# A gated cross-attention and mixture-of-experts kernel: the weighing of values in fp32 in every batch, and the context's 192 rows in chunks of 128 and 64

### What does this kernel compute?

```python
# cross-attention, gated
qp = layernorm(x) @ Wq.T                     # x: (8, 512, 256)
kp, vp = ctx @ Wk.T, ctx @ Wv.T              # ctx: (8, 512, 192)
scores = einsum('bhqd,bhkd->bhqk', qh, kh) * 64 ** -0.5
attn = softmax(scores)
x = x + tanh(g_xattn) * ((attn @ vh).merge_heads() @ Wo.T + bo)
# mixture of experts, gated
z = layernorm(x)
xf = z.reshape(4096, 256)
probs = softmax(ln(xf, router) @ router_w.T + router_b)
gates = top2(probs), divided by their sum
ys[e] = gelu(ln(xf, expert e) @ W1[e].T + B1[e]) @ W2[e].T + B2[e]
out = x + tanh(g_ffn) * sum over e of gates[:, e] * ys[e]
```

### What does the change do?

In batches 0 to 6 the turned probabilities and the values stay in fp32 and are weighed by four fp32 products per unit, as in batch 7; the low part of the turned probabilities (VectorE) and of the values is no longer made, and VectorE alone takes v out of PSUM. VectorE takes the low parts of xT and zT straight from PSUM, and ScalarE's copy of them for GpSimd goes. The chain for z's scale on GpSimd has two links in place of seven. The context lies in a chunk of 128 rows and one of 64; the 64 rows stand twice, on the lower partitions for their low part and on the upper for their high part, so that k and v take five products each in place of six (per 128 output features for k, per 128 tokens for v). A load of the context, and of Wk and Wv, is three transfers in place of one. The units in which side steps, statistics, normalisations and w1 and w2 splitting are done are moved, the early tiles are 9 in place of 7 (36 in all, as before), and two parts of the planning of the tiles stand later.

```diff
@@ -26,9 +26,9 @@
 TILE = 256
-SCALAR_HIGH = range(7)
-EARLY_TILES, SINGLE_TILES = 7, 3
-LATE_TILES, MIXED_TILES, PAIRS = 18, 7, 4
+SCALAR_HIGH = range(9)
+EARLY_TILES, SINGLE_TILES = 9, 3
+LATE_TILES, MIXED_TILES, PAIRS = 16, 7, 4
 FULL_TILES = EARLY_TILES + LATE_TILES
...
@@ -267,71 +260,57 @@
         POST = ["oT0", "oT1", "out0", "out1", "zT0", "zT1", "logits", "prefix"]
-        UNIT_OF = {"oT0": 1, "oT1": 1.5, "xT0": 2, "out0": 2.5, "xT1": 3, "out1": 3.5, "k0": 5, "k1": 6, "q0": 7, "q1": 8,
-                   "zT0": 9.5, "zT1": 10, "v0": 11, "logits": 12, "v1": 13, "prefix": 15}
+        UNIT_OF = {"oT0": 1, "oT1": 1.5, "xT0": 2, "out0": 2.5, "xT1": 3, "out1": 3.5, "k0": 4.5, "k1": 6, "q0": 7, "q1": 8,
+                   "zT0": 9.5, "zT1": 10, "v0": 10.5, "logits": 12, "v1": 13, "prefix": 14}
...
-        AT = {"ctx_high": 0, "z_norm": (7, 7, 8, 8), "gap": 15, "w1_high": (4, 5), "x_stats": (6, 7, 8, 9), "x_norm": (13, 14, 14, 15),
-              "z_stats": (3, 3, 4, 4), "o_norm": (5, 9, 14), "w1_first": (4, 5, 10, 11)}
-        LAST_O_NORM = (5, 9, 13)
-        LAST_W2_HIGH = {0: (2,), 2: (3,), 3: (4,), 4: (5,), 5: (6,), 6: (7,), 11: (8,), 12: (9,), 13: (10,), 14: (11, 12)}
-        LAST_W2_LOW = {1: (2,), 3: (3,), 4: (4,), 5: (5,), 6: (6,), 7: (7,), 12: (8,), 13: (9,), 14: (10, 11)}
-        FIRST_W2 = {13: 0, 14: 1}
+        AT = {"ctx_high": 0, "z_norm": (7, 7, 8, 8), "gap": 14, "w1_high": (6, 9), "x_stats": (4, 4, 6, 7), "x_norm": (12, 12, 13, 13),
+              "z_stats": (3, 3, 4, 4), "o_norm": (5, 9, 13), "w1_first": (5, 6, 11, 12)}
+        LAST_W2_HIGH = {0: (2,), 2: (3,), 3: (4,), 4: (5,), 5: (6,), 6: (7,), 9: (8,), 10: (9,), 11: (10,), 14: (11, 12)}
+        LAST_W2_LOW = {1: (2,), 3: (3,), 4: (4,), 5: (5,), 6: (6,), 7: (7,), 10: (8,), 11: (9,), 12: (10,), 14: (11,)}
+        FIRST_W2 = {7: 0, 9: 1}
         X_AHEAD = 2
-        ROUTE = {(12, 3): (0, 1, 2, 3), (13, 0): (4, 5), (13, 1): (6, 7), (14, 0): (8, 9), (14, 1): (10, 11)}
+        ROUTE = {(12, 3): (0, 1, 2, 3), (13, 0): (4, 5, 6, 7), (13, 1): (8, 9, 10, 11)}
...
@@ -682,7 +667,8 @@
                 pool.wait_ge(ctx_hi_done, b + 1)
-                pool.tensor_tensor(ctx_lo[0:KVP], ctx_in[0:KVP], ctx_hi[0:KVP], ALU.subtract).then_inc(ctx_lo_done, 1)
+                pool.tensor_tensor(ctx_hi[0:KV2, 1, :], ctx_in[0:KV2, 1, :], ctx_hi[0:KV2, 1, :], ALU.subtract)
+                pool.tensor_tensor(ctx_lo, ctx_in[:, 0, :], ctx_hi[:, 0, :], ALU.subtract).then_inc(ctx_lo_done, 1)
@@ -697,13 +683,8 @@
                 pool.tensor_tensor(rs[:, 8, :], mv[:, 1, :, 0], minus[:, :], ALU.mult)
-                link(z_step, c + 1, pool.tensor_scalar(rs[:, 2, :], var, LN_EPS, None, ALU.add))
-                link(z_step, c + 2, pool.tensor_tensor(rs[:, 3, :], rs[:, 2, :], half[:, :], ALU.pow))
-                link(z_step, c + 3, pool.tensor_tensor(rs[:, 4, :], rs[:, 3, :], rs[:, 3, :], ALU.mult))
-                link(z_step, c + 4, pool.tensor_tensor(rs[:, 5, :], rs[:, 4, :], var, ALU.mult))
-                link(z_step, c + 5, pool.tensor_scalar(rs[:, 5, :], rs[:, 5, :], LN2_EPS, None, ALU.add))
-                link(z_step, c + 6, pool.tensor_tensor(rs[:, 6, :], rs[:, 5, :], half[:, :], ALU.pow))
-                link(z_step, c + 7, pool.tensor_tensor(rs[:, 7, :], rs[:, 3, :], rs[:, 6, :], ALU.mult))
+                link(z_step, c + 1, pool.tensor_scalar(rs[:, 2, :], var, 1.0 + LN2_EPS, LN_EPS * LN2_EPS, ALU.mult, ALU.add))
+                link(z_step, c + 2, pool.tensor_tensor(rs[:, 7, :], rs[:, 2, :], half[:, :], ALU.pow))
                 pool.tensor_tensor(rs[:, 9, :], rs[:, 8, :], rs[:, 7, :], ALU.mult).then_inc(z_scale_ready, 1)
@@ -728,13 +709,6 @@
-            def turned_low(step):
-                dst_hi, dst_lo = {"xT": (xT_hi, xT_lo), "zT": (zrT_hi, zrT_lo)}[step.kind]
-                pool.wait_ge(turned_hi, step.k + 1)
-                pool.wait_ge(turned_copied, step.k - 1)
-                pool.tensor_tensor(dst_lo[:, step.half, :], turned[step.half], dst_hi[:, step.half, :], ALU.subtract).then_inc(turned_lo, 1)
@@ -744,38 +718,31 @@
             def batch(b, par):
-                final = b == B - 1
+                final, pieces = b == B - 1, w1_pieces(b)
                 if not final:
                     ctx_low(b + 1)
-                    if b > 1:
-                        residual(b - 1)
-                else:
+                if b > 1:
                     residual(b - 1)
+                if final:
                     scatter(b - 2, (0,))
-                for n in w1_pieces(b)[:2]:
-                    w1_scale(n, n % 2)
-                for step in steps_of(b):
-                    if step.kind == "xT":
-                        turned_low(step)
+                    scale_of_z(b - 1)
+                    scatter(b - 2, (1,))
+                    return
+                w1_scale(pieces[0], 0)
                 if b > 0:
                     scale_of_z(b - 1)
-                if final:
-                    scatter(b - 2, (1,))
-                for n in w1_pieces(b)[:2]:
+                w1_scale(pieces[1], 1)
+                w1_low(pieces[0], 0)
+                if b + X_AHEAD < B and b > 0:
+                    scale_of_x(b + X_AHEAD)
+                w1_low(pieces[1], 1)
+                for n in pieces[2:]:
+                    w1_scale(n, n % 2)
+                if b == 0:
+                    scale_of_x(X_AHEAD)
+                for n in pieces[2:]:
                     w1_low(n, n % 2)
-                if b == B - 2:
-                    pool.wait_ge(pv_mm, b * UNITS)
-                    pool.memset(v_last[:, :, :, HD:HDS], 1.0).then_inc(values_one, 1)
-                for n in w1_pieces(b)[2:]:
-                    w1_scale(n, n % 2)
-                for step in steps_of(b):
-                    if step.kind == "zT":
-                        turned_low(step)
-                if b + X_AHEAD < B:
-                    scale_of_x(b + X_AHEAD)
-                for n in w1_pieces(b)[2:]:
-                    w1_low(n, n % 2)
-                if b > 1 and not final:
+                if b > 1:
                     scatter(b - 2)
@@ -825,30 +792,20 @@
             def ctx_high(b):
-                act.wait_ge(ctx_loaded, 16 * (b + 1))
+                act.wait_ge(ctx_loaded, 48 * (b + 1))
...
                     act.wait_ge(side_mm, (b - 1) * 16 if not isinstance(b, int) else max((b - 1) * 16, 8))
-                act.activation(ctx_hi[0:KVP], ctx_in[0:KVP], ACT.Copy).then_inc(ctx_hi_done, 1)
+                act.activation(ctx_hi[:, :, :], ctx_in[:, :, :], ACT.Copy).then_inc(ctx_hi_done, 1)
...
-                if step.kind in ("out", "logits", "prefix"):
+                if step.kind in ("v", "out", "logits", "prefix"):
                     return
...
                 c, src = step.half, bank_m[step.bank]
-                if step.turned:
-                    act.activation({"xT": xT_hi, "zT": zrT_hi}[step.kind][:, c, :], src, ACT.Copy).then_inc(turned_hi, 1)
-                    if step in FIRST:
-                        return
-                    wait(act, turned_lo, step.k - 1)
-                    act.activation(turned[step.half], src, ACT.Copy).then_inc(turned_copied, 1)
-                elif step.kind in ("oT", "zT"):
-                    act.activation((oT_hi if step.kind == "oT" else zrT_hi)[:, c, :], src, ACT.Copy).then_inc(side_hi, 1)
-                elif step.kind == "v" and b == B - 1:
-                    act.activation(v_last[:, 2 * c:2 * c + 2, :, 0:HD], src.rearrange("p (j h d) -> p j h d", j=2, h=HEADS), ACT.Copy, scale=1.0 / W_SCALE).then_inc(side_hi, 1)
-                elif step.kind == "v":
-                    act.activation(v_hi[par][:, 2 * c:2 * c + 2, :, 0:HD], src.rearrange("p (j h d) -> p j h d", j=2, h=HEADS), ACT.Copy, scale=1.0 / W_SCALE).then_inc(side_hi, 1)
+                if step.kind in ("xT", "oT", "zT"):
+                    act.activation({"xT": xT_hi, "oT": oT_hi, "zT": zrT_hi}[step.kind][:, c, :], src, ACT.Copy).then_inc(side_hi, 1)
                 else:
@@ -919,7 +876,7 @@
                     wait(act, pv_mm, g - 1)
-                    act.activation(pT[t] if final else pT_hi[t], bank_t[t], ACT.Copy).then_inc(pT_hi_done, 1)
+                    act.activation(pT[t], bank_t[t], ACT.Copy).then_inc(pT_done, 1)
                     if final and u == UNITS - 1:
...
@@ -1075,21 +1033,19 @@
                         pe.wait_ge(ctx_lo_done, b + 1)
+                    cols, pairs = slice(c * P, (c + 1) * P), []
                     if kind == "q":
-                        w, a, rows = (wq_hi, wq_lo), (xT_hi, xT_lo), P
+                        for k in range(2):
+                            pairs += three(wq_hi[:, k, cols], wq_lo[:, k, cols], xT_hi[:, k, :], xT_lo[:, k, :])
                     else:
-                        w, a, rows = (wk_hi, wk_lo), (ctx_hi, ctx_lo), KVP
-                    pairs = []
-                    for k in range(2):
-                        cols = slice(c * P, (c + 1) * P)
```

(111 more changed lines are left out.)

57 lines of the change are left out of this document (21 added, 36 removed).

### Where does the old version spend its time?

One profiled execution on the slowest core, in us unless ns is written; L12 is line 12 of the kernel. 1 busy time (PEld: TensorE's weight loads), 2 busy tenths in 40 slices (PEclk: granted clock), 3 DMA queues, 4 the chain that ended last, 5 costly groups with the idle time before them and its releaser, 6 DMA issues.

```text
span 768.0 us, 22695 instructions
## 1 busy us (share of the span) xinstructions
PE 711.1 (93%) x7218; PEld 597.3 (78%) x7219; DVE 595.5 (78%) x1431; ACT 448.3 (58%) x905; POOL 369.6 (48%) x337
## 2 busy tenths in 40 slices
PE   8798989898989897888999899998999999999995
PEld 6566776767676766787888788998998899989984
DVE  6787999889898988877578877767777677777763
ACT  3687889888888886777665343344433333333321
POOL 3586547878888887434336332231330433223323
PEclk9898999999999999988999999999999999999998
DMA  8653444645454545564336422454227423222313
GB/s 230 199 144 98 111 132 123 176 124 174 122 176 114 157 106 184 187 194 162 81 54 183 73 51 48 97 140 125 44 50 254 69 42 55 45 52 41 55 16 40
DMA packets 68720, 86.92 MB, mean 113 GB/s; under 512 B 7200, under 2 KB 61728, under 8 KB 68448
## 3 DMA queue, kind: packets, MB, share of 16 engines
q1 hardware_dynamic: 55120, 67.63, 30.4%
q0 software_dynamic: 13520, 18.23, 13.7%
HBM read 44.25 MB, written 29.00 MB: 95 GB/s over the span
## 4 chain that ended last, share of the span: by engine, by line
PE 52%; POOL 16%; DVE 10%; issue 9%; ACT 8%; DMA 2%; DVEq 1%; ACTq 0%; POOLq 0%; SPq 0%
PE psum L1051 47%; POOL expert_rows L728 4%; POOL stage L717 3%; PE psum L1134 2%; ACT arena L904 2%; PE psum L1178 1%; POOL arena L685 1%; DVE arena L1547 1%; PE psum L1074 1%; POOL arena L736 1%; ACT arena L922 1%; DVE late L1701 1%; DMA out<-v_y,y_idx 1%; DVE v_z L1672 1%; DVE neg_max L1647 1%
## 5 line engine op out<-in xcount | busy, mean ns | idle before, releaser
L980 ACT ACTIVATE late<-psum,b_s 128x256 f32<-128x256 f32 (+1 forms) x320 | 124.9, 450 | 139.3 <-PE psum L1051 139.2
L1051 PE MATMUL psum<-arena,late 128*128 x1728 | 194.6, 273 | 1.0 <-DVE late L1701 0.6
L1051 PE MATMUL psum<-v_z,w_hi 128*128 128x256 f16 (+1 forms) x1248 | 186.9, 262 | 4.2 <-DVE v_z L1681 3.9
L1051 PEld LDWEIGHTS psum<-arena,late 128*128 128x128 f16 x1728 | 168.7, 98 | 21.2 <-issue 1.8
L1051 PE MATMUL psum<-v_z,w_lo 128*128 128x256 f16 x496 | 135.5, 273 | 0.0
L1051 PEld LDWEIGHTS psum<-v_z,w_hi 128*128 x1248 | 116.6, 98 | 17.4 <-issue 6.0
L798 POOL DMA_INDIRECT acc_rows<-v_y,y_idx x36 | 58.0, 1611 | 132.9 <-DVE v_y L1727 108.7
L798 POOL DMA_INDIRECT out<-v_y,y_idx x34 | 54.1, 1591 | 125.6 <-DVE v_y L1727 85.2
L1701 DVE TENSOR_TENSOR late<-late 128x512 f16<-128x512 f32 x144 | 98.5, 692 | 6.2 <-ACT late L993 2.1
L904 ACT ACTIVATE arena<-psum,neg_max 128x512 f32<-128x512 f32 x128 | 88.2, 690 | 11.8 <-DVE neg_max L1647 11.8
L1647 DVE TENSOR_REDUCE neg_max<-psum 128x1 f32<-128x512 f32 x128 | 87.1, 681 | 10.1 <-PE psum L1051 9.0
(11 more groups left out here) (245 smaller groups left out, 1190.2 us busy)
## 6 DMA issues: line engine op xcount, KB each, us to landing
arena<-arena SPq DMA_DIRECT2D x96, 128.0 KB, 2.4
rows_r<-expert_rows SPq DMA_DIRECT2D x32, 260.0 KB
stage<-in_w1T SPq DMA_DIRECT2D x16, 512.0 KB, 5.9
arena<-in_x SPq DMA_DIRECT2D x8, 512.0 KB, 4.3
late<-in_x SPq DMA_DIRECT2D x8, 512.0 KB, 4.9
late<-in_w2T SPq DMA_DIRECT2D x8, 512.0 KB, 5.4
acc_rows<-late SPq DMA_DIRECT2D x8, 512.0 KB, 3.0
stage<-in_w2T SPq DMA_DIRECT2D x8, 512.0 KB, 5.2
```

The source lines that it names most:

```text
L980: last = act.activation(hid[:, m, cols], bank_h[m][:, cols], ACT.Gelu, bias=b1_s[:, bass.ds(e * HC + 2 * m + i, 1)], scale=1.0 / W_SCALE)
L1051: last = pe.matmul(dst, a, b_, start=start and i == 0, stop=stop and i == len(pairs) - 1)
```

### How fast was the old version?

| | before |
|---|---|
| median of 3 runs | 768.72 us |
| the profiled execution's own time | 769.73 us |
| its span | 768.0 us |
| mean granted clock of TensorE | 0.974 |
| PE busy | 711.1 us (93%) |
| PEld (weight loads) busy | 597.3 us (78%) |
| DVE busy | 595.5 us (78%) |
| ACT busy | 448.3 us (58%) |
| POOL busy | 369.6 us (48%) |
| instructions | 22695 |
| chain that ended last | PE 52%, POOL 16%, DVE 10%, issue 9%, ACT 8% |

### What did the forecast say?

The prediction took PE alone to bound the attention stage, at 40.6 us of work a batch. From 768.7 us it added 12 for six batches and 2 for the first, less 3 for gaps: 780 us, range 769 to 791.

### Faster or slower?

New time over old: 1.023, so slower.

The changed kernel takes 786.93 us (median of 4 runs, 786.33 to 787.72) against 769.5 us before (median of 4, 767.2 to 770.43): the ratio is 1.023, 95% interval 1.020 to 1.026. It is 17 us slower; 780 us was forecast. The profiled execution's span went from 768.0 to 784.6 us.

The account below looks back on a forecast made before the run.

Parts of the forecast that it names:

- That PE would bound the stage alone: Attention stage, batches 0 to 6: PE's work rises to 40.6 us a batch, above the old period, so no other engine sets the time.
- what fp32 weighing costs it: Weighing on PE: 0.84 us a unit in fp32 against 0.37 in f16, 0.47 us x 16 = 7.5 us more per batch.
- That about 1 us of waits would stay in a batch: Middle batches: about 1 us of PE waits left, for the normalisation and the prefix, making a batch 41.6 us.
- the same sum without the saving (34 + 7.5 + 1): PE per batch: some 34 us of old slots, 7.5 us added by fp32 weighing, about 1 us of waits.
- 0.9 us back: k and v on PE: two 512-wide and four 256-wide products fewer, at 0.22 and 0.11 us each, save 0.9 us per batch.
- The old length of a batch, 39.5 us: Attention stage before the change: a batch taken as 39.5 us, with PE's slots some 34 us of it.
- The start, +2 forecast: First, thinner batch: 2 us longer.
- The last batch and the experts, -3 forecast: PE's 2.35 us gap in the last batch and others like it may shrink with the new timetable and two more early tiles: -3 us.
- The way to the other side: Denser PE keeps its clock full where granted 0.91, giving back 12 us or more; gaps go too: 765 us; faster, chance 0.12.
- +12 forecast over six batches: Middle batches: each takes 41.6 us, 2 us more than before, so six batches add 12 us.

### Why the prediction held in its cause and missed some of its terms

**The main cause.** The kernel became 17 us slower because TensorE, which had about 5 us of slack in a batch of 38.8 us, was given more work than that and now runs without a gap: 42.36 us a batch, 100% busy. The slack is an estimate: with the fp32 weighing and the old chunks a batch without a gap took 41.72 us, and with 7.5 us less for the weighing that is 34.2 us of work, 4.6 less than 38.8. Two parts of the change gave TensorE the work. With the fp32 weighing and the timetable alone, and the context in its old chunks, the kernel took 779.3 us against 770.4 before (ratio 1.011): 9 us. The new chunks on top made it 786.9: some 7.5 us more. No run puts the old timetable back; but with the new timetable and half of the fp32 products left out, a middle batch took 36.8 us, so it isn't the timetable that makes it long. A middle batch of the kernel before (start:end, length, busy time of PE, PEld, DVE, ACT and POOL, PEclk, DMA share, GB/s):

```profile
195.32:234.10 38.78, 35.80 (x423) 26.96 (x422) 34.29 (x86) 33.64 (x65) 31.62 (x32) 1.00 0.52 148
```

PE looks 92% busy there, with 3 us to spare: a group of records lasts longer than it holds PE (twelve f16 products 0.53 us against 0.37), its end counts as busy before a wait, and so the slack reads smaller than it is. The waits shown in that batch are for VectorE (its normalisation of the attention's result, 0.9 us, and its choice of the two experts, 0.8 us) and for ScalarE's exponentials (0.6 us).

**That PE would bound the stage alone, and what fp32 weighing costs it: right.** The prediction took 0.84 us for a fp32 weighing against 0.37 us for f16, from two lines of the trace before, 7.5 us a batch. The trace after shows 0.84 us for most weighings of every middle batch, 0.92 to 0.95 for some. With half of the fp32 products left out a batch fell from 42.36 to 36.77 us and the kernel to 748.7 us. VectorE fell from 35.1 to 28.7 us a batch, where 27 was forecast, and ScalarE from 34.3 to 31.0 as forecast; in the middle batches that was worth nothing, since PE waited for neither any more.

**That about 1 us of waits would stay in a batch: missed, on the good side.** No wait of PE is left between 66 and 318 us, 1 us a batch less than forecast, 6 us over six. With the chunks of before, a batch took 41.72 us, where the same sum without the saving (34 + 7.5 + 1) gives 42.5.

**"0.9 us back" for the four and two products fewer: this step failed.** The terms were counted at the steps of full products, 0.22 and 0.11 us, and the last product has 64 rows. A step into or out of it is 0.1 us longer, so v with ten products takes 1.49 us where twelve took 1.31, and k with five takes 1.27 where six took 1.30, with up to 0.1 us more on the turn or weighing behind. A batch became 0.64 us longer (41.72 to 42.36) and not 0.9 shorter. With the last product over all 128 rows, its extra rows zero, a batch took 40.83 us: 0.89 us less than with six products, and the kernel 777.3 us, still 7 more than before the change. The forecast saving was there, and the size of the product took it away; the error is 1.5 us a batch, 9 us over six. The trace shows the step as a weight load that starts with its product, after 0.21 us without a load, instead of ahead of it. The Trainium skill says in "TensorEngine Tiling (Array Packing)", Key Properties, that changing the tiling mode drains TensorE. If a product of 64 rows among ones of 128 counts as such a change, these steps agree with it; the runs show the time and not what the engine does in it.

**The old length of a batch, 39.5 us: mis-sized.** The sum went up from 39.5 us a batch. From one k to the next the six batches before took 233.4 us, 38.9 each, and the five after the first 38.4 on average. That puts 3.6 us more between before and after over the six batches, and it has nothing to do with the change.

**The start, +2 forecast, +3.0 measured.** 2.9 us of it come from the chunks: with these undone the first product of k for batch 1 was back at 39.6 us (39.5 before, 42.5 after). The first product of all starts 1.2 us later with them (10.9 against 9.8 us): each context, Wk and Wv comes in three transfers, and VectorE makes two subtractions ahead of it. Another 1.0 us goes with the 64-row products, for with the last product over all 128 rows k for batch 1 started at 41.5 us; the rest wasn't traced. The forecast gave its 2 us to the heavier weighing in the first batch; with that weighing and the old chunks the start took 0.1 us more than before, so this term named the wrong cause, and that it came out near is luck.

**The last batch and the experts, -3 forecast, -6.3 measured.** From the first k for batch 7 to the turn of the second tile's rows the time hardly changed, 72.8 us before and 73.1 after, though some eleven weighings of batch 6 in it are now fp32, about 5 us of work more by 0.47 each: PE's waits fell from 10.1 to 5.4 us, and the clock rose from 0.93 to 0.95. One of these waits is the 2.35 us for ScalarE's exponentials that was expected to shrink; no wait in the same stretch is longer than 1.9 us now. The gain of 3.9 us was made behind it, between the turns of the second and of the third tile's rows. PE alone there (length, busy, PEclk, DMA share, GB/s), before and then after:

```profile
345.64:365.45 19.81, 16.68 (x133) 0.81 0.49 170
```

```profile
368.81:384.43 15.62, 14.77 (x134) 1.00 0.37 117
```

A wait of 3.1 us for VectorE's normalisation became one of 0.8, and the clock that had been granted at 0.81 was full: 2.3 and about 1.9 of the 4.2 us between them. With the old chunks and the rest of the change the last batch gained 3.8 us as well, so it comes from the fp32 weighing or the timetable; no run tells these two apart here. In the experts, the planning of the tiles had made two tiles take 25.3 us together; spread over more early tiles they take 21.8, which is PE's own time. With the new chunks alone in the old kernel this gap grew, the clock fell to half for 5 us, and the kernel took 779.5 us; so the chunks cost about as much in the old kernel as in the changed one (9 and 7.5 us), but mostly in another place.

**The way to the other side.** The rival had a denser PE keep its clock and win 12 us or more. The first half came true: the mean granted clock rose from 0.974 to 0.987, and from 66 to 356 us it is full, where from 300 to 356 us it had been 0.85. But in the middle batches there was next to nothing to give back, since the clock was at 0.99 from 66 to 300 us before as well. What the start, the last batch and the experts made of clock, waits and chunks is in their sums, -3.3 us together, against the 19.9 us of the middle batches.

In sum: +12 forecast over six batches and 19.9 measured, +2 and 3.0, -3 and -6.3. Of the 8 us missed over the six batches, the saving of the chunks is 9 and the old length of a batch 3.6; the waits that didn't stay take 6 off, and about 1 is left to rounding and small terms. So 780 us lay 7 us under the 786.9 by misses on both sides: the saving and the old length made it too low, the waits and the larger gain behind the middle batches made it less so. That the total was this near is in part luck.

### What carries over to other kernels?

Before moving work from two engines onto a third, add up the third's own slots, start to start, and not its busy share: the slack is what it can take for nothing, and all beyond that is paid in full. Count a product by its rows and by its neighbours' rows: one of 64 rows among 128-row ones cost two steps of 0.1 us, and padding it to 128 rows with zeros was faster than running it at 64. In a fp32 product with few columns the columns aren't what is paid: half as many products took 0.39 us in place of 0.84, and twice the columns 0.89; fewer columns than 65 weren't tried. And take the old length of a stage from the same marks as the new one will be: a period that is read 0.6 us too long is 3.6 us over six batches.

### What did the runs show of the hardware?

- Eight fp32 records of 65 columns held TensorE 0.84 us and eight of 130 columns 0.89 us; the eight loads of 128x128 in fp32 span 0.97 to 1.08 us in most weighings of both, against 0.42 to 0.62 us for twelve f16 loads. The Trainium skill, "TensorE: Matmul & The Clock Gate", section "Weight-path perf modes — Fast Weight Load (FWL) and DoubleRow", says that the fast weight load is on with 128 weights that are not FP32, and these loads agree with it.
- Products of 96 rows, all alike, stepped at the same 0.11 us as products of 128 rows. Only the alternation of 128 and 64 rows cost time. Whether the 64 rows' place on the upper partitions has a part in it wasn't tried.
- Behind one wait of 3.2 us TensorE's clock was granted at 0.50 in the five microseconds from 430 us; behind one of 2.2 us at the same place in the kernel before it stayed at full. Two traces, one place.
